# One level of Strassen's seven-product scheme for both products of the FFN in a post-norm transformer layer

## Chip, cores and metric

One Trainium2 chip, eight cores. Each core runs the same program on its own batch element (x is [8, 2048, 2048]); there is no traffic between cores. The metric is the device time of one execution in microseconds, of the slowest core.

## The reference

What matters of it:

```python
q, k, v = x @ Wq, x @ Wk, x @ Wv                     # [2048, 2048] for each batch element
scores = (q.T @ k) / sqrt(64)                        # attention over features: [2048, 2048]
attn = swapaxes(softmax(scores) @ v.T, 1, 2) @ Wo
x = layernorm(x + attn)
w1_q, w2_q = absmean_quant(w1), absmean_quant(w2)    # sign(w) where |w| >= 0.7 * mean|w|, else 0
h = gelu(x @ w1_q.T + b1)                            # w1 is [8192, 2048]
x = layernorm(x + h @ w2_q.T + b2)                   # w2 is [2048, 8192]
```

A quantized weight is -1, 0 or 1. The threshold needs the mean of |w| over all 16.8 million weights, so both matrices are read once for it and a second time to be quantized.

## The kernel before

The block size is 128; a tile of 2048 columns has 4 chunks of 512, one PSUM bank each (8 banks). Each engine has its own program and all order between engines is by semaphores, written out by hand.

The attention is reassociated into matrix products of 2048 x 2048 x 2048, 1024 matmuls of 128 x 128 x 512 each: G = x^T x (L294 to L330, about half by symmetry, with transposes), T (L333), scores (L363), softmax, B (L380), the M stage (L406 to L419) and the y stage (L433 to L454). ScalarE meanwhile sums |w| of w1 and w2 in 128 loads (`stat`, L700).

- **M stage** (L406): 16 row blocks of 4 results with 16 matmuls each. VectorE copies each result from PSUM to mm (L580). The y stage needs all of mm for its first result.
- **Y stage** (L433): for each of 16 token blocks s, 4 results; x_ft tile s is loaded by GpSimd (L224). VectorE adds the residual (L621), works out the layer norm (L633 to L645) and writes a bf16 copy xb, that TensorE transposes (`x2_transposes`, L422) and ScalarE copies into x2 (`x2_copy`, L719). GpSimd adds b2 to the f32 row (L226) and stores it to x2_h in HBM (L228).
- **First FFN product** (`h_mms`, L457): 64 feature blocks f, 4 chunks, 16 matmuls each: 4096 matmuls at L472. Banks 0 to 3 and 4 to 7 take turns. ScalarE does GELU on the four banks at once (L745) and stores the block to h_h in HBM (L748).
- **Quantization** (`quant`, L587): VectorE makes a mask w <= -t (L599), then (w >= t) - mask (L601). SyncE loads the f32 rows (`qload`, L244) into three buffers. The order is `qseq` (L162): w1 block f+2 beside product f, and 44 blocks of w2 spread between them; the other 20 behind. All of w2_q stays in SBUF as fp8, 128 KB of each partition.
- **Second FFN product** (L490 to L516): for each token block s, 64 K blocks x 4 chunks, 4096 matmuls at L502 and L513, h pieces of 512 KB read back from HBM (`hload`, L175). VectorE adds the residual row loaded from x2_h (L674), ScalarE sums squares (L757), VectorE normalizes (L690), ScalarE's queue stores y (L765). The last block is finished chunk by chunk.

The lines that the arithmetic of VectorE rests on are these:

```python
v.tensor_scalar(msk[:], qs[q % 3][:], thr[:, 2 + k:3 + k], None, op0=ALU.is_le)
v.drain()
v.scalar_tensor_tensor(dst[:], qs[q % 3][:], thr[:, k:k + 1], msk[:],
                       op0=ALU.is_ge, op1=ALU.subtract, saturate=False).then_inc(v_q, 1)
```

## Time and profile before

| | us |
|---|---|
| median of 2 runs | 3058.84 (3058.7 to 3058.98) |
| the profiled execution | 3059.49 |
| its span, slowest core | 3058.0 (the eight: 3055.2 to 3058.0) |

The span goes from the first to the last instruction of the slowest core; the execution's own time is 1.5 us longer. Matmul durations in the rows (379 ns) are latencies of pipelined instructions, so the pace of matmuls is read from the start of the first and of the last of a stretch. In a timeline row the columns are start, duration, engine, line, operation, tiles written <- read, shapes, count, and in brackets the idle time of that engine before it with what ended it. A group of matmuls in one row has its whole duration.

### The profile page before, as it was taken

The page shows a single profiled execution, that of the slowest core. Times are in us where ns is not written, and L with a number is a line of the kernel's source. Part 1 is how long each engine was busy: PE and PEld are TensorE (multiplying, and loading weights), DVE is VectorE, ACT ScalarE, POOL GpSimd, SP SyncE. Part 2 cuts the span into 40 slices and gives each one's busy share as a digit, 9 for nine tenths or more (in the row PEclk, how much of TensorE's full clock was granted, in tenths as well). Part 3 has the DMA queues.
Part 4 walks back from the last instruction along what each step waited for, and adds up shares of the span by engine and source line. Part 5 has one row for each costly group of instructions (what it writes and reads, how often), then busy time and mean ns, then how long its engine had stood idle before and what let it go on. Part 6 is the DMA issues. An engine that isn't in the chain of part 4 may idle for free.

```text
span 3058.0 us, 34229 instructions; the slowest of 8 cores (3055.2 to 3058.0 us)
## 1 busy us (share of the span) xinstructions
PE 3018.0 (99%) x14330; PEld 1381.1 (45%) x14330; DVE 889.3 (29%) x1155; ACT 526.4 (17%) x566; POOL 134.8 (4%) x133
## 2 busy tenths in 40 slices
PE   5999999999999999999999999999999999999998
PEld 2544444444444444444444444444444444444443
DVE  0221133321112255344443534444550100100101
ACT  0442033444310022211111111111000000000000
POOL 1000000000000043300000000000000000000000
PEclk9999999999999999999999999999999999999999
DMA  9887166688860167464544545455772222322320
GB/s 180 256 260 186 28 172 200 182 250 256 244 156 14 35 173 187 137 211 156 184 155 168 174 163 178 160 179 175 205 237 71 71 88 69 90 69 62 97 62 28
DMA packets 202232, 456.32 MB, mean 149 GB/s; under 512 B 140128, under 2 KB 140128, under 8 KB 161120
## 3 DMA queue, kind: packets, MB, share of 16 engines
q1 hardware_dynamic: 173856, 336.65, 35.0%
q0 software_dynamic: 16272, 67.15, 11.9%
q10 hardware_dynamic: 11952, 50.34, 4.1%
q8 instruction: 115, 1.88, 0.3%
q14 instruction: 37, 0.30, 0.0%
HBM read 437.35 MB, written 67.11 MB: 165 GB/s over the span
## 4 chain that ended last, share of the span: by engine, by line
PE 98%; DMA 2%; POOL 0%; another core or an unknown queue 0%; ACT 0%; DVE 0%; issue 0%; ACTq 0%; DVEq 0%; POOLq 0%
PE ps L472 29%; PE ps L502 27%; PE ps L444 7%; PE ps L416 7%; PE ps L386 7%; PE ps L374 7%; PE ps L355 7%; PE ps L324 3%; PE ps L513 2%; DMA xa<-x_tm 2%; PE ps L429 0%; POOL xa L197 0%; PE ps L317 0%; PE ps L299 0%
## 5 line engine op out<-in xcount | busy, mean ns | idle before, releaser
L502 PE MATMUL ps<-w2q,hp 128*128 128x512 fp8e4 x3840 | 829.0, 379 | 0.0
L502 PEld LDWEIGHTS ps<-w2q,hp 128*128 128x128 bf16 x3840 | 375.1, 98 | 453.7
L472 PE MATMUL ps<-x,w1qa 128*128 128x512 bf16 x2048 | 447.6, 379 | 0.0
L472 PE MATMUL ps<-x,w1qb 128*128 128x512 bf16 x2048 | 447.4, 379 | 0.0
L599 DVE TENSOR_SCALAR msk<-qs,thr 128x2048 bf16<-128x2048 f32 x128 | 164.6, 1286 | 499.9 <-PE ps L472 463.6
L472 PEld LDWEIGHTS ps<-x,w1qb 128*128 128x128 bf16 x2048 | 200.1, 98 | 241.9
L472 PEld LDWEIGHTS ps<-x,w1qa 128*128 128x128 bf16 x2048 | 199.9, 98 | 241.6
L702 ACT ACTIVATE sb<-sb 128x2048 f32<-128x2048 f32 x128 | 244.0, 1907 | 267.9 <-DMA sb<-w_t 267.9
L745 ACT ACTIVATE hst<-ps,b1s 128x2048 bf16<-128x2048 f32 x64 | 125.9, 1967 | 741.7 <-PE ps L472 741.6
L674 DVE SCALAR_TENSOR_TENSOR qs<-ps,qs 128x512 f32<-128x512 f32 x64 | 40.6, 688 | 690.3 <-PE ps L502 643.8
L444 PE MATMUL ps<-mm,xf 128*128 128x512 bf16 x1024 | 223.6, 379 | 0.0
L355 PE MATMUL ps<-wr,gg 128*128 128x512 bf16 x1024 | 221.2, 379 | 0.0
L416 PE MATMUL ps<-bm,wr 128*128 128x512 bf16 x1024 | 221.2, 379 | 0.0
L374 PE MATMUL ps<-tt,wr 128*128 128x512 bf16 x1024 | 221.2, 379 | 0.0
L386 PE MATMUL ps<-wr,pp 128*128 128x512 bf16 x1024 | 221.2, 379 | 0.0
L757 ACT ACTIVATE msk<-qs 128x512 bf16<-128x512 f32 x64 | 39.5, 618 | 816.9 <-DVE qs L674 816.8
L374 PEld LDWEIGHTS ps<-tt,wr 128*128 128x128 bf16 x1024 | 100.1, 98 | 121.0
L416 PEld LDWEIGHTS ps<-bm,wr 128*128 128x128 bf16 x1024 | 100.0, 98 | 121.0
L386 PEld LDWEIGHTS ps<-wr,pp 128*128 128x128 bf16 x1024 | 100.0, 98 | 121.0
L355 PEld LDWEIGHTS ps<-wr,gg 128*128 128x128 bf16 x1024 | 99.9, 98 | 120.6
L444 PEld LDWEIGHTS ps<-mm,xf 128*128 128x128 bf16 x1024 | 99.5, 98 | 117.4
L601 DVE SCALAR_TENSOR_TENSOR w2q<-qs,thr,msk 128x2048 fp8e4<-128x2048 f32 x64 | 150.5, 2352 | 4.8
(74 smaller groups left out, 1146.9 us busy)
## 6 DMA issues: line engine op xcount, KB each, us to landing
sb<-w_t SPq DMA_DIRECT2D x128, 1024.0 KB, 6.3
qs<-w_t SPq DMA_DIRECT2D x128, 1024.0 KB, 6.5
h_h<-hst ACTq DMA_DIRECT2D x64, 512.0 KB, 2.9
hp<-h_h SPq DMA_DIRECT2D x64, 512.0 KB, 4.8
xz<-x_tm SPq DMA_DIRECT2D x16, 1024.0 KB, 8.3
x_h<-xz POOLq DMA_DIRECT2D x16, 1024.0 KB, 4.7
qs<-x_h SPq DMA_DIRECT2D x16, 1024.0 KB, 8.4
y<-qs ACTq DMA_DIRECT2D x15, 1024.0 KB, 4.5
```

The costliest lines, as they stand in the source:

```text
L324: m = t.matmul(bank(i % 6)[:, lo - c * 512:512], xa[:, s * E + r * P:s * E + r * P + P], xa[:, s * E + lo:s * E + c * 512 + 512], start=(s ...
L355: m = t.matmul(ob, gg[:, k * E + i * P:k * E + i * P + P], wr[(4 * fc + k // 4) % 8][:, (k % 4) * 512:(k % 4) * 512 + 512], start=(k == 0) ...
L374: m = t.matmul(bank(4 * (e % 2) + c), wr[w % 8][:, k * P:k * P + P], tt[:, k * E + c * 512:k * E + c * 512 + 512], start=(k == 0), stop=(k ...
L386: m = t.matmul(bank(n % 8), pp[:, k * E + f * P:k * E + f * P + P], wr[w % 8][:, (k % 4) * 512:(k % 4) * 512 + 512], start=(k == 0), stop= ...
L416: m = t.matmul(bank(n % 8), wr[w % 8][:, k * P:k * P + P], bm[:, k * E + jc * 512:k * E + jc * 512 + 512], start=(k == 0), stop=(k == NB - 1))
L444: m = t.matmul(bank(n % 6), xf[s % 2][:, k * P:k * P + P], mm[:, k * E + jc * 512:k * E + jc * 512 + 512], start=(k == 0), stop=(k == NB - 1))
L472: m = t.matmul(bank(4 * (f % 2) + c), w1q[f % 2][:, k * P:k * P + P], x2[:, k * E + c * 512:k * E + c * 512 + 512], start=(k == 0), stop=( ...
L502: m = t.matmul(bank(4 * (s % 2) + c), hp[n % 8][:, (k % 16) * P:(k % 16) * P + P], w2q[k][:, c * 512:c * 512 + 512], start=(k == 0), stop= ...
L599: v.tensor_scalar(msk[:], qs[q % 3][:], thr[:, 2 + k:3 + k], None, op0=ALU.is_le)
L601: v.scalar_tensor_tensor(dst[:], qs[q % 3][:], thr[:, k:k + 1], msk[:], op0=ALU.is_ge, op1=ALU.subtract, saturate=False).then_inc(v_q, 1)
L702: a.activation(sb[i % 2][:], sb[i % 2][:], AF.Abs, accum_out=sacc[:, i:i + 1]).then_inc(a_st, 1)
L745: a.activation(hst[f % 2][:], ps[:, 2048 * (f % 2):2048 * (f % 2) + 2048], AF.Gelu, bias=b1s[:, f:f + 1]).then_inc(a_h, 1)
```

## The change

Both FFN products are split into 2 x 2 quadrants and computed by seven products of half size in each dimension (Winograd's order of sums, named P1 to P7).

- **First product.** 32 groups g in place of 64 blocks f. A group takes w1 blocks 2g and 2g+1 (one from each half of the features), and each product is 2 chunks x 8 matmuls: 112 matmuls for a group, 3584 in all. VectorE makes four sums of w1 quadrants for each group (`w1_sums`, bf16, 1024 columns), and once eight sums of x2 quadrants (`x2_sums`, 4096 columns each). The seven results go through VectorE: seven sums of a two-bank result with an f32 tile (ua, ub, uc, ud). ScalarE copies P1 out of PSUM and does GELU on four f32 tiles of 1024 columns. P4's banks need P7's eviction (U3), P3's banks P5's (U4); P1 of the next group needs its weight sums.
- **Sums of h.** GpSimd makes four sums of the quadrants of h for each group (`hsums`), behind its last GELU; ScalarE's queue then stores 14 pieces of the group to h_c.
- **w2.** Nothing of w2 stays in SBUF. VectorE quantizes a pair of w2 tiles into a staging buffer, GpSimd makes four sums of fp8 quadrants (`tsums`) and stores the seven operands to w2_c in HBM. 24 tiles are quantized in the M stage (two in each of the blocks i = 4 to 15), 8 in the y stage (s = 2 to 9), 30 in groups 1 to 30 of the first product and 2 in group 31. Staging is double up to pair 11 and single behind it; its second buffer shares memory with the third x_ft buffer, so x_ft tile 2 waits for the store of pair 11.
- **Second product.** Two halves of the tokens in 7 passes each; a pass is 4 quarters of K x 4 row blocks x 8 K blocks x 2 chunks = 256 matmuls, 3584 in all. Each quarter loads an operand of h (1 MB) and of w2 (1 MB) into one of five buffer pairs. VectorE adds the passes up in 8 f32 rows in SBUF; GpSimd adds x2 and b2 into them (the b2 sum in the y stage goes).
- **Thresholds.** The matmul with ones goes; each threshold's partial sums go through HBM (`spread`, two small DMAs), that of w2 first, and the first quantization comes when all statistics are there.

Its core, cut:

```diff
+        m_tiles = lambda i: range(2 * i - 8, 2 * i - 6) if i >= 4 else ()
+        y_tile = lambda s: 24 + s - 2 if 2 <= s < 10 else None
+        qseq = [(2, j) for j in range(32)] + [(1, 0), (1, 1)]
+        for g in range(NG):
+            qseq += [(1, 2 * g + 2), (1, 2 * g + 3)] if g + 1 < NG else [(2, 62), (2, 63)]
+            if 1 <= g < NG - 1:
+                qseq.append((2, 31 + g))
...
+        w_buf = lambda p: p % 2 if p < 12 else 0
...
+        h_order = lambda g: (("P1", "P2", "P5", "P7", "P6", "P4", "P3") if g == 0 else
+                             ("P1", "P6", "P7", "P5", "P2", "P4", "P3"))
...
+        f_order = ("P1", "P6", "P7", "P2", "P4", "P5", "P3")
...
+                def tsums(p):
+                    b = w_buf(p)
+                    q = lambda i: stg[b][:, i * H:i * H + H]
+                    g.wait_ge(v_q, q_of[(2, 2 * p + 1)] + 1)
+                    g.tensor_tensor(q(4), q(1), q(0), op=ALU.subtract, saturate=False).then_inc(g_t, 1)
+                    g.wait_ge(g_t, 4 * p + 1)
+                    g.tensor_tensor(q(5), q(3), q(4), op=ALU.subtract, saturate=False).then_inc(g_t, 1)
+                    g.wait_ge(g_t, 4 * p + 2)
+                    g.tensor_tensor(q(6), q(2), q(5), op=ALU.subtract, saturate=False).then_inc(g_t, 1)
+                    g.tensor_tensor(q(1), q(3), q(1), op=ALU.subtract, saturate=False).then_inc(g_t, 1)
+                    g.wait_ge(g_t, 4 * p + 4)
+                    g.dma_start(out=bass.AP(w2_c, p * H, [[NG * H, P], [P * NG * H, 7], [1, H]]),
+                                in_=stg[b][:]).then_inc(d_ws[b], 16)
...
+                g.wait_ge(d_ws[1], 16 * w_out(1, 11))
+                xfload(2)
...
+                def hsums(i):
+                    h = lambda k: hst[i % 2][:, k * H:k * H + H]
+                    s = lambda k: hss[:, k * H:k * H + H]
+                    g.wait_ge(a_h, 4 * i + 4)
+                    if i >= 1:
+                        g.wait_ge(d_ss, 16 * i)
+                    else:
+                        g.wait_ge(t_y, 64)
+                    g.tensor_tensor(s(0), h(1), h(3), op=ALU.add).then_inc(g_hs, 1)
+                    g.wait_ge(g_hs, 4 * i + 1)
+                    g.tensor_tensor(s(1), s(0), h(0), op=ALU.subtract).then_inc(g_hs, 1)
+                    g.wait_ge(g_hs, 4 * i + 2)
+                    g.tensor_tensor(s(2), h(2), s(1), op=ALU.subtract).then_inc(g_hs, 1)
+                    g.tensor_tensor(h(1), h(0), h(1), op=ALU.subtract).then_inc(g_hs, 1)
+                for i in range(NG):
+                    if i >= 1:
+                        hsums(i - 1)
+                    if i >= 2 and i % 2 == 0:
+                        tsums((31 + i) // 2)
+                tsums(31)
+                hsums(NG - 1)
...
-                    g.tensor_tensor(xz[s % 3][:], xz[s % 3][:], b2b[:], op=ALU.add).then_inc(g_b2, 1)
...
+                    for i in range(4):
+                        g.wait_ge(d_r2[i], 16 * (4 * hf // 2 + 1))
+                        g.tensor_tensor(xr[i][:], xr[i][:], b2b[:], op=ALU.add).then_inc(g_b2, 1)
+                    for i in range(4):
+                        g.wait_ge(g_b2, 8 * hf + i + 1)
+                        g.wait_ge(v_f, 4 * (7 * hf + 2) + i + 1)
+                        g.tensor_tensor(rr[0][i][:], rr[0][i][:], xr[i][:], op=ALU.add).then_inc(g_r, 1)
...
+                prior = {"P1": "11", "P6": "U2", "P7": "21", "P5": "12"}
+                own = {"P4": "U3", "P3": "U4"}
+                for g in range(1, NG):
+                    t.wait_ge(v_s, g + 1)
+                    for name in h_order(g):
+                        if name == "P2":
+                            t.wait_ge(a_c, g + 1)
+                        elif name in prior:
+                            t.wait_ge(v_u, u_cnt(g - 1, prior[name]))
                         else:
...
+                            t.wait_ge(v_u, u_cnt(g, own[name]))
+                        for c in range(2):
+                            product(g, name, c)
...
-                for f in range(2, NF):
-                    for c in range(4):
-                        h_mms(f, c)
...
+                for n in range(13):
+                    for kg in range(4):
+                        m = 4 * n + kg
+                        f_ready(m)
+                        for i in range(4):
+                            if kg == 0:
+                                if n > 0:
+                                    t.wait_ge(v_f, 4 * (n - 1) + i + 1)
+                                else:
+                                    t.wait_ge(v_u, u_cnt(NG - 1, ("11", "U2", "21", "12")[i]))
+                            last = f_mms(m, i, 0, 8, (0, 1))
...
                 def quant(q):
                     which, j = qseq[q]
-                    v.wait_ge(d_q[q % 3], 16 * (q // 3 + 1))
+                    g, b = j // 2, j % 2
                     if which == 1:
-                        if j >= 2:
-                            v.wait_ge(t_h, 5 if j == 2 else 4 * (j - 1))
-                        dst = w1q[j % 2]
-                    else:
-                        dst = w2q[j]
-                    k = which - 1
-                    if q >= 1:
-                        v.wait_ge(v_q, q)
-                    v.tensor_scalar(msk[:], qs[q % 3][:], thr[:, 2 + k:3 + k], None, op0=ALU.is_le)
-                    v.drain()
-                    v.scalar_tensor_tensor(dst[:], qs[q % 3][:], thr[:, k:k + 1], msk[:],
+                        if b == 0:
+                            if g == 0:
+                                v.wait_ge(d_ws[1], 16 * w_out(1, 11))
+                            elif g == 1:
+                                v.wait_ge(d_x2[1], 16 * 5)
+                                v.wait_ge(d_x2[2], 16 * 5)
+                            else:
+                                v.wait_ge(t_h, 7 * (g - 1))
+                        dst = pq[g % 2][b][:]
+                    else:
+                        w = w_buf(g)
+                        if b == 0 and w_out(w, g) > 1:
+                            v.wait_ge(d_ws[w], 16 * (w_out(w, g) - 1))
+                        dst = stg[w][:, b * 2 * H:b * 2 * H + 2 * H]
+                    k = 2 - which
+                    v.wait_ge(d_q[q % 2], 16 * (q // 2 + 1))
+                    v.tensor_scalar(dst, qs[q % 2][:], thr[:, 2 + k:3 + k], None, op0=ALU.is_le,
+                                    saturate=False if which == 2 else None)
+                    v.drain()
+                    v.scalar_tensor_tensor(dst, qs[q % 2][:], thr[:, k:k + 1], dst,
                                            op0=ALU.is_ge, op1=ALU.subtract, saturate=False).then_inc(v_q, 1)
...
+                def w1_sums(g):
+                    a, b, s = pq[g % 2][0], pq[g % 2][1], psum[g % 2]
+                    v.wait_ge(v_q, q_of[(1, 2 * g + 1)] + 1)
+                    if g == 0:
+                        v.wait_ge(t_y, 60)
+                    v.tensor_tensor(s[0][:], b[:, 0:H], b[:, H:2 * H], op=ALU.add)
+                    v.drain()
+                    v.tensor_tensor(s[1][:], s[0][:], a[:, 0:H], op=ALU.subtract)
+                    v.drain()
+                    v.tensor_tensor(s[2][:], a[:, H:2 * H], s[1][:], op=ALU.subtract)
+                    v.drain()
+                    v.tensor_tensor(b[:, 0:H], a[:, 0:H], b[:, 0:H], op=ALU.subtract).then_inc(v_s, 1)
...
+                        v.tensor_tensor(part(xt[0], 0), part(x2, 8192), part(x2, 0), op=ALU.subtract
+                                        ).then_inc(v_xt, 1)
...
+                def next_pair(g):
+                    quant(q_of[(1, 2 * g + 2)])
+                    quant(q_of[(1, 2 * g + 3)])
+                for g in range(NG):
+                    if 1 <= g < NG - 1:
+                        next_pair(g)
+                    elif g == NG - 1:
+                        quant(q_of[(2, 62)])
+                        quant(q_of[(2, 63)])
+                    v.wait_ge(t_h, h_cnt(g, "P6"))
+                    v.wait_ge(a_c, g + 1)
+                    if g >= 1:
+                        v.wait_ge(a_h, a_cnt(g - 1, "12"))
+                    else:
+                        v.wait_ge(d_x2[0], 16 * 6)
+                    v.tensor_tensor(ub[:], two(h_bank["P6"]), ua[:], op=ALU.add).then_inc(v_u, 1)
+                    v.wait_ge(t_h, h_cnt(g, "P7"))
+                    v.wait_ge(v_u, u_cnt(g, "U2"))
+                    v.tensor_tensor(uc[:], two(h_bank["P7"]), ub[:], op=ALU.add).then_inc(v_u, 1)
+                    if 1 <= g < NG - 1:
+                        quant(q_of[(2, 31 + g)])
+                    v.wait_ge(t_h, h_cnt(g, "P5"))
+                    v.wait_ge(v_u, u_cnt(g, "U3"))
+                    v.tensor_tensor(ud[:], two(h_bank["P5"]), uc[:], op=ALU.add).then_inc(v_u, 1)
+                    v.tensor_tensor(ub[:], two(h_bank["P5"]), ub[:], op=ALU.add).then_inc(v_u, 1)
+                    v.wait_ge(t_h, h_cnt(g, "P2"))
+                    v.wait_ge(v_u, u_cnt(g, "U2"))
+                    v.tensor_tensor(ua[:], two(h_bank["P2"]), ua[:], op=ALU.add).then_inc(v_u, 1)
+                    if g == 0:
+                        next_pair(0)
+                    if g + 1 < NG:
+                        w1_sums(g + 1)
+                    v.wait_ge(t_h, h_cnt(g, "P4"))
+                    v.wait_ge(v_u, u_cnt(g, "22"))
+                    v.tensor_tensor(uc[:], two(h_bank["P4"]), uc[:], op=ALU.add).then_inc(v_u, 1)
+                    v.wait_ge(t_h, h_cnt(g, "P3"))
+                    v.wait_ge(v_u, u_cnt(g, "U4"))
+                    v.tensor_tensor(ub[:], two(h_bank["P3"]), ub[:], op=ALU.add).then_inc(v_u, 1)
...
+                def hstore(g):
+                    a.wait_ge(g_hs, 4 * g + 4)
+                    a.dma_start(out=bass.AP(h_c, g * 512, [[NG * 512, P], [P * NG * 512, 8], [1, 512]]),
+                                in_=hst[g % 2][:]).then_inc(d_hs[g % 2], 16)
+                    a.dma_start(out=bass.AP(h_c, 8 * P * NG * 512 + g * 512,
+                                            [[NG * 512, P], [P * NG * 512, 6], [1, 512]]),
+                                in_=hss[:]).then_inc(d_ss, 16)
```

## Rows read from the trace of the kernel before

**Rows 1.** The page: busy time, and TensorE and its clock in 40 slices.
```profile
PE 3018.0 (99%) x14330; PEld 1381.1 (45%) x14330; DVE 889.3 (29%) x1155; ACT 526.4 (17%) x566; POOL 134.8 (4%) x133
...
PE   5999999999999999999999999999999999999998
...
PEclk9999999999999999999999999999999999999999
```

**Rows 2.** The page: chain that ended last, by engine and by line.
```profile
PE 98%; DMA 2%; POOL 0%; another core or an unknown queue 0%; ACT 0%; DVE 0%; issue 0%; ACTq 0%; DVEq 0%; POOLq 0%
PE ps L472 29%; PE ps L502 27%; PE ps L444 7%; PE ps L416 7%; PE ps L386 7%; PE ps L374 7%; PE ps L355 7%; PE ps L324 3%; PE ps L513 2%; DMA xa<-x_tm 2%; PE ps L429 0%; POOL xa L197 0%; PE ps L317 0%; PE ps L299 0%
```

**Rows 3.** Windows of core 4: B, M, y, first and second FFN product.
```profile
core 4: us, PE busy (x) PEld busy (x) DVE busy (x) ACT busy (x) POOL busy (x), PEclk, DMA share, GB/s
629.00:851.00 222.00, 222.00 (x1031) 100.44 (x1030) 44.29 (x64) 88.47 (x90) 10.06 (x19) 1.00 0.86 247
851.00:1050.00 199.00, 199.00 (x924) 90.09 (x923) 40.33 (x60) 6.01 (x6) 3.70 (x7) 1.00 0.24 57
1050.00:1290.00 240.00, 240.00 (x1305) 116.63 (x1304) 113.39 (x260) 64.74 (x65) 89.12 (x45) 1.00 0.58 159
1290.00:2188.00 898.00, 898.00 (x4162) 406.44 (x4161) 404.87 (x223) 127.17 (x65) 1.48 (x2) 1.00 0.52 173
2188.00:3058.00 870.00, 860.74 (x3988) 389.35 (x3986) 133.25 (x287) 47.44 (x147) 0.00 (x0) 1.00 0.32 92
```

**Rows 4.** Timeline: first matmuls of both FFN products, and the last result's eviction.
```profile
1279.58 7.07 PE L472 MATMUL ps<-x,w1qa 128*128 128x512 bf16 x32
...
2164.52 35.78 PE L502 MATMUL ps<-w2q,hp 128*128 128x512 fp8e4 x165
...
3048.84 0.69 DVE L674 SCALAR_TENSOR_TENSOR qs<-ps,qs 128x512 f32<-128x512 f32 x1 [13.11 <-PE ps L513]
```

**Rows 5.** Timeline: VectorE beside GpSimd's sum in the y stage, two places.
```profile
1124.38 1.28 DVE L599 TENSOR_SCALAR msk<-qs,thr 128x2048 bf16<-128x2048 f32 x1
1124.62 5.41 POOL L226 TENSOR_TENSOR xz<-xz,b2b 128x2048 f32<-128x2048 f32 x1 [6.47 <-DVE xz L645]
1125.76 6.42 DVE L601 SCALAR_TENSOR_TENSOR w1qa<-qs,thr,msk 128x2048 bf16<-128x2048 f32 x1
1130.59 0.58 POOL L228 DMA_DIRECT2D x_h<-xz  x1 [0.56 <-POOL xz L226]
...
1200.53 4.51 POOL L226 TENSOR_TENSOR xz<-xz,b2b 128x2048 f32<-128x2048 f32 x1 [8.84 <-DVE xz L645]
...
1200.90 0.68 DVE L621 SCALAR_TENSOR_TENSOR xz<-ps,xz 128x512 f32<-128x512 f32 x1
```

**Rows 6.** Timeline: GELU and two quantizations in the first FFN product.
```profile
1405.11 1.97 ACT L745 ACTIVATE hst<-ps,b1s 128x2048 bf16<-128x2048 f32 x1 [11.85 <-PE ps L472]
1405.13 1.29 DVE L599 TENSOR_SCALAR msk<-qs,thr 128x2048 bf16<-128x2048 f32 x1 [6.28 <-PE ps L472]
1406.49 2.35 DVE L601 SCALAR_TENSOR_TENSOR w1qa<-qs,thr,msk 128x2048 bf16<-128x2048 f32 x1
...
1408.95 1.29 DVE L599 TENSOR_SCALAR msk<-qs,thr 128x2048 bf16<-128x2048 f32 x1
1410.32 2.35 DVE L601 SCALAR_TENSOR_TENSOR w2q<-qs,thr,msk 128x2048 fp8e4<-128x2048 f32 x1
```

**Rows 7.** Groups by line and shape: count, then busy us, mean ns and idle before.
```profile
L534 DVE COPY gg<-ps 128x1024 bf16<-128x1024 bf16 x8 | 5.4, 681 | 0.0
```

**Rows 8.** Timeline: end of the y stage, last eviction and last norm.
```profile
1278.96 0.69 DVE L621 SCALAR_TENSOR_TENSOR xz<-ps,xz 128x512 f32<-128x512 f32 x1 [2.76 <-PE ps L444]
...
1282.02 0.16 DVE L606 TENSOR_TENSOR s2t<-ns 128x1 f32<-128x1 f32 x1 [2.11 <-ACT xb L730]
...
1284.90 1.34 DVE L645 TENSOR_SCALAR xz<-xz,rstd,mr 128x2048 f32<-128x2048 f32 x1
```

**Rows 9.** Timeline: end of the weight statistics; a copy of mm at block 4.
```profile
866.92 1.91 ACT L702 ACTIVATE sb<-sb 128x2048 f32<-128x2048 f32 x1 [5.79 <-DMA sb<-w_t]
...
893.35 0.69 DVE L580 CAST mm<-ps 128x512 bf16<-128x512 f32 x1 [2.76 <-PE ps L416]
```

**Rows 10.** DMA issues: KB each, median us from issue to landing.
```profile
x_h<-xz POOLq DMA_DIRECT2D x16, 1024.0 KB, 4.7
...
xf<-x_ft POOLq DMA_DIRECT2D x16, 512.0 KB, 8.3
```

655 lines of the change are left out of this document (412 added, 243 removed).

## Prediction

> **What bounds the kernel now.** I read the page's busy shares and slices first: TensorE is busy 99% of the span, VectorE 29%, GpSimd 4%, and TensorE's granted clock is full in every slice [rows 1]. Then the chain of work that ended last: 98% of it is TensorE, and two lines hold 56%, L472 (first FFN product) and L502 (second) [rows 2]. Then the windows, one for each stage: in the first product (1290 to 2188) TensorE fills the window, VectorE has 404.9 of 898 us and GpSimd next to nothing [rows 3]. So today only fewer matmuls shorten the kernel, and what may take their place is VectorE, whose work the change multiplies. The first product's matmuls run from 1279.6 to 2164.5, 884.9 us; the second's from there to the last result at 3048.8, 884.3 us [rows 4]. With 4096 matmuls in each that is 0.216 us for one. The sum is made against the profiled execution: 3059.5 us, span 3058.0 us; it lies 0.7 us over the median of the runs.
>
> **What goes.** Seven products of half size for eight: 3584 matmuls for each FFN product in place of 4096. 512 x 0.216 = 110.5 us less in each, 221 in all, if TensorE stays the bound.
>
> **Second product.** 14 passes of 256 matmuls, 55.3 us each. A quarter of a pass (13.8 us) needs two loads of 1 MB, so 150 GB/s, with five buffers ahead; 247 GB/s was carried under full matmuls [rows 3]. VectorE evicts 4 x 1024 columns in a pass (about 5 us). GpSimd's row sums, 4.51 us for 2048 columns [rows 5], come to 18 to 40 us a pass, each inside the pass ahead of its reader. The first pass needs the last stored quarter of K only 41 us after its start; last eviction, GELU, four GpSimd sums, store and load are some 25 us. The tail keeps its form. I take the full -110.5 (bounds: -113 and -95).
>
> **First product: TensorE and VectorE alone.** It becomes 32 groups of 112 matmuls, 24.2 us each. VectorE has in each group three quantizations: 1.29 us for the mask, 2.35 for the compare, 3.8 from start to start with a wait on its own result that the new code drops [rows 6]: 3.75. Seven sums of a two-bank PSUM result with an SBUF tile: 512 columns take 0.68 [rows 5], 512 more add 0.53 at one a clock, so 1.22, with the gap 1.25. Four weight sums of 1024 bf16: no row has that form. The nearest is a copy of 1024 bf16, 0.68, two columns a clock [rows 7]; the other end is one column a clock, 1.22 by the row of 512. I take 0.75 with the gap, as type and width match. So 11.2 + 8.75 + 3.0 = 23.0 us, 95% of a group: alone, it would just fit.
> The Trainium skill, "VectorE: DVE Perf Modes", section on the perf-mode tier table, gives a bf16 tensor_tensor in SBUF 1224 ns at 2048 columns; a weight sum would be about 0.65 to 0.7 us by it (an estimate).
>
> **First product: GpSimd beside it.** GpSimd gets four sums of h quadrants in every group and four sums of w2 quadrants in every second, 1024 columns each, bf16 and fp8. The row for its sum is 4.51 us at 2048 f32 [rows 5]. Half the columns: 2.26 us if the cost goes by columns, 1.13 in bf16 if by bytes, 4.5 if most of it is fixed. I take 2.26: VectorE's compare takes the same time to an fp8 as to a bf16 tile, so by columns is the nearer picture.
> The Trainium skill, "GPSIMD Engine Reference", section on side-by-side cycle accounting, puts a two-input sum at about 2.6 cycles an element on each core; 1024 columns would be 2.2 us by it whatever the type (an estimate).
>
> What this does to VectorE stands in [rows 5]. At 1124.62 a GpSimd sum is issued while the mask runs (to 1125.66); it ends at 1130.03, 4.37 us after the mask. The compare behind it, 2.35 us alone, shows 6.42 and ends at 1132.18, 2.15 us after the sum. So mask, compare and GpSimd sum take turns, a whole instruction at a time, and a handover saves some 0.17 us. An eviction from PSUM beside the same kind of sum (1200.90) keeps its 0.68: it runs free. The weight sums read two SBUF tiles as the compare does; I let them take turns too.
> The Trainium skill, "SBUF — State Buffer", section on the shared port pair, has the same as a rule: an exclusive lock, taken by issue order, against VectorE instructions in a two-port mode or with two SBUF inputs. It speaks against the offload to GpSimd here: by it half of what leaves VectorE's queue comes back as waiting. This trace's 6.42 against 2.35 agrees.
>
> One group, counted from E, the end of the last eviction of the group before. GELU frees the h sums at E+1.35 (half of 1.97 us [rows 6] and the gaps). VectorE has two quantizations there, four instructions; the first three GpSimd sums fall between these (one that needs its forerunner starts 0.56 later [rows 5]) and hold VectorE 3 x 2.26 = 6.8 us; the fourth lies under two evictions. Seven handovers give back 1.2. Odd group: 23.0 + 6.8 - 1.2 = 28.6 us. In an even group the w2 sums come behind the third quantization: the first and part of the second lie under three evictions, the rest holds the weight sums by 1.5 + 2 x 2.26 = 6.0, less 1.0 of handovers: 33.6. Mean 31.1 against TensorE's 24.2. Bounds: what takes turns is 3 x 3.64 + 4 x 0.68 + 6 x 2.26 = 27.2 us a group, less than which it can't be if they do; with nothing overlapped it is 23.0 + 13.6 = 36.6. TensorE then waits for the weight sums and for banks, up to 6 us in an even group; should its clock fall there to 1.2 GHz, the 5 us that product P6 is ahead of its eviction cover that.
>
> Opening: VectorE makes eight sums of x2 (4096 bf16: 2.2 us each at two columns a clock, 4.3 at one). One stands ahead of the last norm, in the 2.1 us that VectorE waits there for ScalarE; seven stand behind it. From the last eviction of y (1278.96) to the end of that norm is 7.3 us [rows 8], so the sums end 22.5 us behind the last matmul of y; from there five evictions, two quantizations, four weight sums and two evictions, 19.3 us, put E of group 0 at 41.6 (TensorE alone: 24.2). Thirty groups: 933. Group 31 has no weight sums, and TensorE ends 22.6 us after its start. 41.6 + 933 + 22.6 = 997 against 884.9: **+112 us**, where matmuls alone would give -110.5.
>
> **Stages ahead of it.** M stage, 13.8 us for a row block: two w2 tiles are quantized in each of the last twelve blocks, and their four GpSimd sums take turns with them: 7.3 + 9.0 - 1.4 and gaps, about 15.3 us. VectorE falls 3.4 us behind in the second block of these and 1.5 in each of the next nine, 17 in all; the quantizations of block 14 then end 8.3 + 17 us behind its matmuls, 11.5 behind those of block 15, and the last copies of mm, which the y stage needs, come behind them: +12 (0 if a GpSimd sum is under 1.5 us, 25 without handovers). The weight statistics end at 868.9, ahead of the first quantization at about 894 [rows 9]. x_ft tile 2 can load only when the stage's last w2 sums are stored: two quantizations in turns, four sums 11 us, store 4.7, load 8.3 [rows 10] end 51 us behind the M stage's last matmul; it is used at 41: +10 (0 with short sums). Y stage: a w2 pair waits until the one staging buffer is stored, some 17 us after its forerunner, and costs VectorE 5 us in two blocks; bank and transpose slack (about 8 us) takes most of it: +6 (0 to 12). The b2 sum that goes was hidden. The two threshold spreads and the added issues on SP have most of a stage to spare: 0.
>
> **Sum.** 3059.5 - 110.5 + 112 + 12 + 10 + 6 = 3089, say **3090 us** (A); its own range 3040 to 3150. The gain of the second product is eaten in the first.
>
> **Rivals.**
> B, the GpSimd sums are short (1.13 us). Odd groups 23.0 + 3.4 - 0.9 = 25.5, even 27.0; stage 41.6 + 788 + 21 = 850, -35; upstream +3: 3059.5 - 35 - 110.5 + 3 = **2917**. For it: no row shows a bf16 sum on GpSimd. Against: it would have to go by bytes.
> C, no turns in these forms. TensorE bounds: 39 + 31 x 24.2 = 789, -96; **2856**. For it: in the old code the two met in only two places. Against: all three forms of [rows 5] appear again.
> E, turns, but with the sums nearly all under evictions, 27.3 us a group: 884, **2975**. Against: the h sums are released exactly at the quantizations.
> D, slower: VectorE's bf16 sums run at one column a clock. With VectorE as the bound, weight sums and x2 sums are on the path: 30 x 4 x 0.47 + 8 x 2.1 = 73 us more, **3163**. It decides from about 1.0 us a weight sum on. For it: the compare, with two SBUF inputs, runs at one a clock; against: one of its inputs is f32.
>
> **Chances.** A 0.46, B 0.24, C 0.12, D 0.10, E 0.08. A measurement of this kernel tells about 2% (61 us) from no change, so the bounds are 2998 and 3120. Faster: B, C and most of E, 0.42. Slower: D and the upper part of A, 0.22. Within 2%: 0.36. The range of 2895 to 3155 holds A, B, E and the lower half of D and leaves out C; the likeliest case's own stands at the sum.
>
> **What would show it.** VectorE over 90% busy in the first product and TensorE with idle time there; the stage near 997 us; compares of 4.6 us among those of 2.35; GpSimd sums of 2.3 us and more; TensorE's idle time at P1, P4 and P3 released by VectorE; even groups 5 us longer than odd; the second product 774 us long with no wait. The forecast is wrong if GpSimd sums are near 1 us, if compares keep 2.35 beside them, if the weight sums take 1.2, or if the second product waits for loads.

## The result, and the profile after

The changed kernel takes 3057.0 us (median), the kernel before 3059.3 beside it: a ratio of 0.9982, interval 0.9974 to 0.9990. That is no change within 2%, though a gain of about 0.2% by the interval; the forecast was a kernel 31 us slower, so its sign was wrong too. Some executions of both ran disturbed (one die at a lower clock): they stand in these two medians, while the ratio and every time given below leave them out. The profiled execution of after is 3056.1 us with a span of 3054.5 (core 6).

The page of after: busy time, TensorE and its granted clock in 40 slices, then the chain by engine. They answer to [rows 1, 2].
```profile
PE 2835.6 (93%) x13114; PEld 1287.2 (42%) x13304; DVE 1519.2 (50%) x1475; ACT 570.4 (19%) x570; POOL 913.8 (30%) x445
...
PE   6999999999999689978888888888879999999998
...
PEclk9999999999999899989999999999999999999999
...
PE 65%; DMA 14%; DVE 10%; DVEq 5%; issue 2%; ACT 2%; POOL 1%; SPq 0%; ACTq 0%; POOLq 0%
```
The windows of after (core 6), cut at the stages: M, y, first and second FFN product. They answer to [rows 3], where the first product's window showed VectorE 404.87 of 898.
```profile
819.00:1076.00 257.00, 223.44 (x1007) 100.95 (x1026) 141.04 (x111) 22.04 (x22) 110.03 (x65) 0.94 0.80 205
1076.00:1319.00 243.00, 237.12 (x1240) 114.53 (x1265) 155.87 (x279) 58.93 (x60) 74.42 (x59) 0.98 0.82 238
1319.00:2263.00 944.00, 810.91 (x3528) 354.12 (x3598) 915.77 (x556) 184.76 (x165) 538.65 (x205) 0.96 0.56 180
2263.00:3054.00 791.00, 776.76 (x3584) 351.22 (x3584) 114.81 (x214) 39.72 (x56) 153.73 (x44) 0.99 0.54 196
```
TensorE no longer fills the first product's window (810.9 of 944); VectorE does, 97% of it. By the starts of each stage's first matmul (before: 824.0, 1045.0, 1279.6, 2164.5; after: 819.2, 1075.9, 1319.0, 2263.4):

| stretch | before | after | difference | predicted |
|---|---|---|---|---|
| up to the M stage | 824.0 | 819.2 | -4.8 | 0 |
| M | 221.0 | 256.7 | +35.7 | +12 |
| y | 234.6 | 243.1 | +8.5 | +16 |
| first product | 884.9 | 944.4 | +59.5 | +112 |
| second product to the span's end | 893.5 | 791.1 | -102.4 | -110.5 |
| span | 3058.0 | 3054.5 | -3.5 | +29.5 |

So a gain of 102 us in the second product was given back by the stages before it. The -4.8 ahead of the M stage isn't put down to anything here: that start lies between 817.8 and 824.0 over all cores and kernels of this study. A stretch also differs between the cores of one execution. In after the M stage takes 242.5 to 256.7 us on the eight cores (median 249.1), the first product 942.9 to 946.7; the table has the slowest core.

VectorE's timeline in the first product of after: one group with no w2 sums (from 1713.68 to 1740.64) and the weight sums of the groups on both sides of it. The compares (L797) and masks (L794) answer to [rows 6].
```profile
1704.38 1.54 DVE L806 TENSOR_TENSOR pqs<-pq 128x1024 bf16<-128x1024 bf16 x1
1705.99 2.33 DVE L808 TENSOR_TENSOR pqs<-pqs,pq 128x1024 bf16<-128x1024 bf16 x1
...
1713.68 1.28 DVE L794 TENSOR_SCALAR pq<-qs,thr 128x2048 bf16<-128x2048 f32 x1
1715.04 2.35 DVE L797 SCALAR_TENSOR_TENSOR pq<-qs,thr,pq 128x2048 bf16<-128x2048 f32 x1
1717.31 3.15 DVE L794 TENSOR_SCALAR pq<-qs,thr 128x2048 bf16<-128x2048 f32 x1
1720.53 4.05 DVE L797 SCALAR_TENSOR_TENSOR pq<-qs,thr,pq 128x2048 bf16<-128x2048 f32 x1
...
1726.96 2.77 DVE L794 TENSOR_SCALAR stg<-qs,thr 128x2048 fp8e4<-128x2048 f32 x1
...
1736.23 0.69 DVE L808 TENSOR_TENSOR pqs<-pqs,pq 128x1024 bf16<-128x1024 bf16 x1
```
GpSimd's timeline in the same stretch: w2 sums (L249 to L254), then the h sums (L307 to L312).
```profile
1701.21 2.01 POOL L249 TENSOR_TENSOR stg<-stg 128x1024 fp8e4<-128x1024 fp8e4 x1 [3.66 <-DVE stg L797]
...
1715.23 4.15 POOL L307 TENSOR_TENSOR hss<-hst 128x1024 bf16<-128x1024 bf16 x1 [3.56 <-ACT hst L1084]
1719.52 2.92 POOL L309 TENSOR_TENSOR hss<-hss,hst 128x1024 bf16<-128x1024 bf16 x1
1722.58 3.99 POOL L311 TENSOR_TENSOR hss<-hst,hss 128x1024 bf16<-128x1024 bf16 x1
1726.54 2.12 POOL L312 TENSOR_TENSOR hst<-hst 128x1024 bf16<-128x1024 bf16 x1
```
The two engines take turns. The h sum issued at 1715.23 meets a compare that began at 1715.04, and shows 4.15 in place of 2.12 alone; the next mask shows 3.15 in place of 1.28, the next compare 4.05 in place of 2.35, the last mask 2.77. Together VectorE is held 1.87 + 1.70 + 1.49 = 5.06 us in this group, so without GpSimd it would be 26.96 - 5.06 = 21.9. The third sum (from 1722.58) lies for the most part under two evictions, which keep their 1.21 and 1.23, and holds nothing more. In the group beside w2 sums the weight sums are held too (1.54, 2.33, 2.33 in place of 0.68 and 0.69). The starts of the last eviction of each group (L942) are 26.95 and 31.11 us apart, in turn, through the whole stage: mean 29.03, and 24.2 would be TensorE alone.

### The profile page after: what moved, and what is told of

The parts are those of the page before. It is cut to its first block, busy times and chain, and to the rows that moved or that the text cites. A ratio compares the mean times of both kernels' runs of the same rounds, so it can differ in the third digit from the quotient of the medians.

```text
span 3054.5 us, 33491 instructions; the slowest of 8 cores (3031.8 to 3054.5 us)
## 1 busy us (share of the span) xinstructions
PE 2835.6 (93%) x13114; PEld 1287.2 (42%) x13304; DVE 1519.2 (50%) x1475; ACT 570.4 (19%) x570; POOL 913.8 (30%) x445
## 3 DMA queue, kind: packets, MB, share of 16 engines
q0 software_dynamic: 23952, 96.51, 15.5%
## 4 chain that ended last, share of the span: by engine, by line
PE 65%; DMA 14%; DVE 10%; DVEq 5%; issue 2%; ACT 2%; POOL 1%; SPq 0%; ACTq 0%; POOLq 0%
PE ps L663 25%; PE ps L614 17%; PE ps L534 7%; PE ps L515 7%; DMA sb<-w_t 7%; PE ps L602 6%; PE ps L484 3%; DVEq L807 3%; DMA qs<-w_t 2%; DVEq L796 2%; ACT sb L1030 2%; DMA xa<-x_tm 2%; DVE pqs L808 1%; DVE pqs L810 1%; DVE ua L932 1%
## 5 line engine op out<-in xcount | busy, mean ns | idle before, releaser
L663 PE MATMUL ps<-wb,ha 128*128 128x512 fp8e4 x3584 | 776.8, 380 | 7.1 <-DMA ha<-h_c 5.6
L663 PEld LDWEIGHTS ps<-wb,ha 128*128 128x128 bf16 x3584 | 351.2, 98 | 432.6 <-issue 11.9
L614 PE MATMUL ps<-x,pq 128*128 128x512 bf16 x1003 | 258.4, 413 | 92.9 <-DVE pq L812 85.1
L602 PE MATMUL ps<-mm,xf 128*128 128x512 bf16 x1000 | 225.0, 383 | 24.1 <-DVE mm L820 18.2
L614 PE MATMUL ps<-xt,pq 128*128 128x512 bf16 x1005 | 232.0, 381 | 5.6 <-DVE uc L923 4.6
L614 PE MATMUL ps<-xt,pqs 128*128 128x512 bf16 x1002 | 230.0, 379 | 1.6 <-ACT x L1049 0.5
L307 POOL TENSOR_TENSOR hss<-hst 128x1024 bf16<-128x1024 bf16 x32 | 105.7, 3303 | 347.5 <-DMA h_c<-hss 257.4
L614 PEld LDWEIGHTS ps<-x,pq 128*128 128x128 bf16 x1024 | 104.8, 104 | 241.0 <-issue 145.0
L797 DVE SCALAR_TENSOR_TENSOR pq<-qs,thr,pq 128x2048 bf16<-128x2048 f32 x64 | 199.5, 3117 | 5.5 <-issue 0.9
L797 DVE SCALAR_TENSOR_TENSOR stg<-qs,thr,stg 128x2048 fp8e4<-128x2048 f32 x64 | 176.9, 2764 | 5.2 <-issue 0.4
L794 DVE TENSOR_SCALAR stg<-qs,thr 128x2048 fp8e4<-128x2048 f32 x64 | 143.8, 2248 | 71.3 <-DMA qs<-w_t 48.3
L1112 ACT ACTIVATE sqd<-rr 128x2048 bf16<-128x2048 f32 x15 | 28.6, 1910 | 694.8 <-DVE rr L947 673.9
```

What stands on the lines that cost most here:

```text
L307: g.tensor_tensor(s(0), h(1), h(3), op=ALU.add).then_inc(g_hs, 1)
L602: m = t.matmul(bank(n % 6), xf[s % 3][:, k * P:k * P + P], mm[:, k * E + jc * 512:k * E + jc * 512 + 512], start=(k == 0), stop=(k == NB - 1))
L614: m = t.matmul(bank(h_bank[name] + c), w1_op(g, name, k), x2_op(name, k, c), start=(k == 0), stop=(k == 7))
L663: mmi = t.matmul(bank(2 * i + c), ha[m % 5][:, k * 512 + i * P:k * 512 + i * P + P], wb[m % 5][:, k * H + c * 512:k * H + c * 512 + 512], ...
L794: v.tensor_scalar(dst, qs[q % 2][:], thr[:, 2 + k:3 + k], None, op0=ALU.is_le, saturate=False if which == 2 else None)
L797: v.scalar_tensor_tensor(dst, qs[q % 2][:], thr[:, k:k + 1], dst, op0=ALU.is_ge, op1=ALU.subtract, saturate=False).then_inc(v_q, 1)
```

## The experiments

Kernels that were run once are given with that time; four carry an interval. "Stage" is the first product, from its first matmul to the first of the second product, unless the text says otherwise.

**Sums made short.** In three kernels GpSimd's sums work on 16 columns in place of 1024 from the second group on (of w2: from the third pair), so most of what they form is left out; everything else, waits and stores, stays.
```
 h sums:   s(0), h(1), h(3)  ->  s(0)[:, 0:n], h(1)[:, 0:n], h(3)[:, 0:n]   (four sums, n = 1024 if i < 1 else 16)
 w2 sums:  q(4), q(1), q(0)  ->  q(4)[:, 0:n], q(1)[:, 0:n], q(0)[:, 0:n]   (four sums, n = 1024 if p < 2 else 16)
```
First the h sums alone:

> The four GpSimd sums of h are cut to 16 columns from group 1 on; waits, stores and all else stay (the values of h that the second product reads are wrong in three of its seven operands). Theory 1 (GpSimd's sums and VectorE's quantizations and weight sums take turns): odd groups fall from 27.0 us to TensorE's 24.2, even ones keep the w2 sums' holds of about 5 us; the stage falls by about 100 us, from 944 to 845, and the kernel to about 2950. Theory 2 (VectorE's own added work is the bound, the sums beside it cost nothing): under 10 us off the stage's 944, about 3050. Theory 3 (the stores of h behind the sums hold ScalarE and so VectorE): the stores stay, so nearly nothing changes either.

Then the w2 sums alone:

> The four GpSimd sums of w2 are cut to 16 columns from the third pair on; stores stay (four of the seven w2 operands are wrong). Theory 1: even groups become like odd ones, 27.0 us; the stage falls by about 60 us to 885, M and y stages by about 10 together; kernel about 2985. Theory 2: no change over 10 us.

Then both:

> Both kinds of GpSimd sums cut to 16 columns (second product computes with wrong sums). Theory 1: every group at TensorE's 24.2 us (VectorE alone needs about 21.9); stage about 790 us, kernel about 2890; compares all at 2.35 us. Theory 2: stage stays over 930.

Measured: without h sums 2940.6 us, stage 834.5; without w2 sums 2972.6, stage 876.7, M stage 233.1; without both 2898.6, stage 799.2, M stage 236.9. In the last every compare was back at 2.35 (groups by line and shape, 1400 to 2100 us of the kernel without sums; answer to L797's 3117 and 2764 ns on the page of after):
```profile
L799 DVE SCALAR_TENSOR_TENSOR pq<-qs,thr,pq 128x2048 bf16<-128x2048 f32 x56 | 131.7, 2351 | 4.9 <-issue 0.9
L796 DVE TENSOR_SCALAR pq<-qs,thr 128x2048 bf16<-128x2048 f32 x56 | 71.6, 1279 | 0.0
```
GpSimd's sums cost the stage 944.4 - 799.2 = 145 us, though in after VectorE stands idle for only 28 of the 944 us: it isn't that it waits for their results, it is their company that costs.
Two of these times hold something else as well. Without w2 sums and without both, TensorE's granted clock was 0.81 in the first 95 us of the y stage on two cores, the slowest among them, and the y stage took 255 us there and 234.5 to 237.1 on the other six; the span of those six is 2866 to 2884 us without both sums and 2926 to 2957 without w2 sums. The stage times aren't touched by it.

**The threshold's write.** In the M stage of after SyncE writes the 128 partial sums of w1's threshold, 4 bytes a partition, to HBM and reads them back spread. SyncE's queue, then VectorE:
```profile
968.03 0.39 SPq L349 DMA_DIRECT2D thr_h<-wacc  x1
986.90 0.33 SPq L352 DMA_DIRECT2D tb<-thr_h  x1
```
```profile
1002.86 1.28 DVE L794 TENSOR_SCALAR stg<-qs,thr 128x2048 fp8e4<-128x2048 f32 x1 [18.16 <-DMA qs<-w_t]
```
The write took 18.9 us, from its issue to that of the read, which waits for it, and VectorE then stood 18.2 us for the next load of w2, which is behind both in the queue. Was it the queue? The second spread moved from SyncE to ScalarE:
```
-                    if i == 9:
-                        spread(1)          # SyncE
+                a.wait_ge(v_acc, 2)        # ScalarE, behind the last stat
+                a.dma_start(out=bass.AP(thr_h, P, ...), in_=wacc[:, 1:2]).then_inc(d_th, 16)
+                a.wait_ge(d_th, 48)
+                a.dma_start(out=tb[:], in_=bass.AP(thr_h, P, ...)).then_inc(d_th, 16)
```


> The second threshold's two small DMAs are issued by ScalarE's queue behind the weight statistics instead of by SyncE between the loads of w2. In the trace the loads stand still for 18.9 us between the small write (968.0) and the small read (986.9). Theory 1 (the queue of loads waits for that write): VectorE's wait of 18.2 us for qs goes, the M stage is 14 to 18 us shorter, kernel about 3040. Rival (the loads are late for bandwidth, the write only happened to lie there): under 4 us of change.

Measured: 3057.2 us, ratio 0.9998 (0.9986 to 1.0009), M stage 256.3: no gain, so the theory that the order in that queue is what costs the time fell. ScalarE's queue in that run:
```profile
951.89 0.35 ACTq L1045 DMA_DIRECT2D thr_h<-wacc  x1
982.03 0.33 ACTq L1047 DMA_DIRECT2D tb<-thr_h  x1
```
The write took 30.1 us there, and loads of w2 on SyncE's queue were late beside it (VectorE waited 14.8 and 11.0 us). So the write itself, and the read with it, goes next: the threshold comes from a matmul with ones, as in the kernel before.
```
-                    if i == 9:
-                        spread(1)
+                        t.matmul(bank(7)[:, 0:2], tb[:], wacc[:], start=True, stop=True).then_inc(t_thr, 1)   # y stage, n == 3; tb holds ones
-                threshold(1)
+                        v.tensor_scalar(thr[:, 1:2], bank(7)[:, 1:2], INV_N, C07, ...)                          # s == 0
```


> The threshold of w1 is formed as in the kernel before, by one small matmul with a tile of ones in the y stage; the write of 128 values to HBM and the spread read of them go out of the M stage (that of w2's threshold stays). Everything else is as in the changed kernel. Theory 'the small write': in the M stage VectorE waited 18.2 us for a load of w2 while that write was in flight, on SP's queue and also when it was issued from ScalarE's, so it is the write itself that holds the loads; without it the M stage takes about 240 us in place of 256.7 and the kernel about 3040. Rival 'the staging stores': the loads are late because the packed stores of w2's products (6.5 us each) and the loads of the weights share the queues; then the M stage stays within 5 us of 256.7 and the kernel within 6 us of 3057.

Measured: 3047.0 us; the M stage took 242.5 in place of 256.7. The theory is right for 14.2 us of the stage by the slowest cores, for 11.0 by the medians of the eight (249.1 and 238.1). The kernel gained 10, not 17: on this run's slowest core the y stage was 8 us longer.

**The sums on VectorE.** Same kernel, with w2's and h's sums in VectorE's order; GpSimd only issues the stores.
```
-                    g.tensor_tensor(s(0), h(1), h(3), op=ALU.add) ...            # four of h, four of w2
+                    v.tensor_tensor(s(0), h(1), h(3), op=ALU.add) ...            # h(g-1) behind the two w1 tiles of group g,
+                                                                                  # w2 behind each odd w2 tile
```


> As the run with the threshold by a matmul, and all sums of h and of w2 are formed by VectorE in its own order (those of w2 behind the quantization of each odd tile, those of h behind the quantizations of the next pair of w1 tiles), GpSimd only issues the transfers. Nothing is left out. Theory 'turns': VectorE's own work without GpSimd beside it was 21.9 us a group by its rows (three quantizations at 3.63, seven evictions at 1.14, four weight sums at 0.77); the four sums of w2 every second group at 0.77 add 1.5 on average and the four of h 3.1, if they take what the weight sums take: 26.5 a group in place of 29.0, stage about 870 and kernel about 2970. Rival 'VectorE's sums at one column a clock' (2 x the price, as the bf16 sums with both operands elsewhere might go): 21.9 + 9.3 = 31.2 a group, kernel about 3100. Rival 'order': the sums stand ahead of evictions that TensorE waits for, and the stage stays at 940 for other waits, kernel about 3040.

Measured: 2978.1 us, stage 896.7. It was run again:

> The kernel of the run with all sums on VectorE once more, for an interval: 2978 as before, ratio to the kernel before 0.973; with the direct first product's 2972.8 this tells whether seven products in the first product, with the sums on VectorE, are worth anything: if the two are within 0.5%, they are not.

There it gave 2982.9 us (median), ratio **0.9750** (0.9733 to 0.9768), stage 896.1. VectorE's sums, of h and of w2, in the first of the two profiles:
```profile
1706.24 0.68 DVE L903 TENSOR_TENSOR hss<-hst 128x1024 bf16<-128x1024 bf16 x1
...
1715.24 1.22 DVE L782 TENSOR_TENSOR stg<-stg 128x1024 fp8e4<-128x1024 fp8e4 x1
```
A bf16 sum takes 0.69, an fp8 one 1.22. Groups are 24.64 and 29.98 us apart. The mean group is 27.3 where 26.5 was expected: the expectation had priced the fp8 sum as the bf16 one, and (1.22 - 0.69) x 4 in every second group is 1.1 us a group; the stage took 896.7 where 870 was expected. That the kernel lay only 8 us over its expected 2970 is luck: against the run that it builds on, the y stage was 14 us shorter and the second product, which waits for nothing here (782.5), 6 us, and the expectation had neither.

**Who is held, and by what.** Two kernels on that. With w2's sums on VectorE, h's sums stay on GpSimd, and the first, the second and the fourth wait for a point in VectorE's order (cut; the store of h also moves behind another GELU):
```
+                    g.wait_ge(v_q, q_of[(1, 2 * n + 3)] + 1)   # before the first
+                    g.wait_ge(v_q, q_of[(2, 31 + n)] + 1)      # before the second
+                    g.wait_ge(v_s, n + 2)                      # before the fourth
```


> As the run with the threshold by a matmul, but w2's sums are VectorE's, and h's sums stay on GpSimd and start only where VectorE is at evictions and not at compares: the first behind the second quantization of a group, the second and third behind the third quantization, the fourth behind the weight sums; the store of h goes behind the GELU of the third block. Nothing is left out. Theory 'only compares and sums with both inputs in SBUF are held, evictions are not': 21.9 + 1.5 = 23.4 a group for VectorE and at most 2.1 of hold for the one sum that can still fall on the weight sums, so 24.2 (TensorE alone) to 26, stage 780 to 835, kernel 2880 to 2935. Rival 'evictions are held as well': each of the four sums (2.12) holds evictions, 23.4 + 8.5 = 31.9, kernel about 3120.

Measured: 3113.6 us, slower than both kernels and near the rival's time, but not for the rival's reason. Groups by line and shape, 1400 to 2200 us of it:
```profile
L305 POOL TENSOR_TENSOR hss<-hst 128x1024 bf16<-128x1024 bf16 x25 | 57.5, 2301 | 327.3 <-DMA h_c<-hss 327.3
L314 POOL TENSOR_TENSOR hst<-hst 128x1024 bf16<-128x1024 bf16 x26 | 55.4, 2131 | 144.9 <-DVE pq L829 144.9
L961 DVE TENSOR_TENSOR uc<-ps,uc 128x1024 f32<-128x1024 f32 x25 | 30.5, 1218 | 0.0
L812 DVE TENSOR_TENSOR stg<-stg 128x1024 fp8e4<-128x1024 fp8e4 x12 | 35.8, 2984 | 0.9
```
Evictions keep 1.21 to 1.22, and the sums that lie beside them (L314) 2.13. Two of VectorE's four w2 sums (fp8, two SBUF inputs) showed 2.98 and 2.95 in place of 1.22. So evictions aren't held, and the 1036 us of this stage must come from the schedule's own waits. GpSimd's first sum of a group stood 327 us in all for the store of the sums before it, VectorE 89 us for loads of w2, and TensorE 144 us for evictions. How these hang together, and what each carries, isn't shown.

In the other, which is the changed kernel but for this, GpSimd has the same number of instructions on the same tiles, but they only write, and are shorter (0.95 us alone):
```
-                    g.tensor_tensor(s(0), h(1), h(3), op=ALU.add) ...   # and three more
+                    g.memset(s(k), 0.0) ...                             # k = 0, 1, 2, and h(1)
```


> The changed kernel with the four sums of h on GpSimd replaced by four memsets of the same tiles (so the packed sums of h are zeros and the products with them are left out of the result); the sums of w2 stay, waits and stores stay. Theory 'a GpSimd instruction that reads SBUF takes turns with VectorE's compares': a memset only writes, so no compare is held by it and the stage is that of the run with short h sums, 834 us, kernel about 2945; a compare beside a memset shows 2.35. Rival 'any GpSimd instruction holds them': stage between 834 and 944 by the memset's own duration, compares beside a memset between 2.35 and 4.05.

Measured: 2938.6 us, stage 831.7. Groups by line, 1400 to 2100 us of it, then GpSimd's and VectorE's timeline at one place:
```profile
L794 DVE SCALAR_TENSOR_TENSOR pq<-qs,thr,pq 128x2048 bf16<-128x2048 f32 x55 | 129.3, 2352 | 4.8 <-issue 0.9
L791 DVE TENSOR_SCALAR pq<-qs,thr 128x2048 bf16<-128x2048 f32 x55 | 81.6, 1484 | 0.0
...
1699.86 3.81 POOL L308 MEMSET hss<- 128x1024 bf16 x3 [19.51 <-DMA h_c<-hss]
...
1702.86 2.35 DVE L794 SCALAR_TENSOR_TENSOR pq<-qs,thr,pq 128x2048 bf16<-128x2048 f32 x1
```
No compare beside a memset is held (55 at a mean of 2352 ns, where the sums made it about 3180), while masks are, a little: 1484 ns against 1279 alone. That the memsets are short isn't the reason: a compare that took turns with one would show up to 0.95 more, and none does. So a compare is held by GpSimd's reading, a mask by its writing too.
The Trainium skill, "SBUF — State Buffer", section "Who interferes with whom", draws this line: an instruction with two SBUF inputs contends only with a GpSimd one that reads SBUF, one in a two-port mode with any, and one with a single SBUF input outside those modes with none. This trace agrees in all three: 2352 ns for the compare beside memsets, 1484 for the mask (2048 columns in 1279 ns alone, which would be such a mode), 1.22 us for the eviction beside sums.

**Only h's sums moved.** As the kernel with all sums on VectorE, but w2's stay with GpSimd.

> As the run with the threshold by a matmul, with only h's sums moved to VectorE; w2's sums stay on GpSimd behind the quantization of each odd tile, where three evictions, the weight sums and two more evictions follow on VectorE. Nothing is left out. Theory 'only SBUF-to-SBUF work is held': the even groups pay the hold of w2's sums on the weight sums as in the changed kernel (4.2 us a pair of groups) in place of VectorE's own 5.3, so 24.6 and 28.8 in turn, mean 26.7, stage about 874 and the kernel about 12 us under the run with all sums on VectorE, 2966. Rival 'equal': a sum costs VectorE as much held as done, and the kernel is within 5 us of 2978.

Measured: 2990.1 us, ratio 0.9772 (0.9751 to 0.9793), stage 895.2, where all sums on VectorE had 2982.9, 0.9750 and 896.1 beside it. The gain of 12 us that the theory promised isn't there. The intervals overlap and the stages are equal within 1 us, so "equal" fits better, though the 7 us between the times are a little over its 5. VectorE beside the w2 sums:
```profile
1729.71 1.21 DVE L937 TENSOR_TENSOR ua<-ps,ua 128x1024 f32<-128x1024 f32 x1
1730.85 1.54 DVE L791 TENSOR_TENSOR pqs<-pq 128x1024 bf16<-128x1024 bf16 x1
1732.46 2.34 DVE L793 TENSOR_TENSOR pqs<-pqs,pq 128x1024 bf16<-128x1024 bf16 x1
```
The even group is 28.78, as expected, but the odd one 25.40 in place of 24.64. TensorE waited for these weight sums, and its next matmuls ran slowly:
```profile
1730.62 3.62 PE L599 MATMUL ps<-x,pqs 128*128 128x512 bf16 x16
1738.23 6.09 PE L599 MATMUL ps<-x,pq 128*128 128x512 bf16 x16 [3.99 <-DVE pq L797]
```
Sixteen matmuls took 6.09 us behind a pause of 3.99, at a granted clock of 0.57, where sixteen took 3.62 at 1.00 ahead of it; VectorE then waited 0.69 us for a product in the next group.

**Seven products in the second FFN product alone.** The first is direct, 64 matmuls a group in four blocks, GELU straight from PSUM:
```
-                    for name in h_order(g):                      # seven products of 8 k
+                    for i, (a, b) in enumerate(h_order):         # four of 16 k
+                        t.wait_ge(a_h, 4 * (g - 1) + i + 1)
```
With it go the sums of x2 and of w1 and the tiles ua to ud; all w2 tiles are quantized in the first product, two a group, and VectorE forms the sums of w2 and of h.

> Only the second product goes by the seven-product scheme; the first is formed directly, four blocks of 128 by 1024 for each pair of w1 tiles (64 matmuls in place of 56 a group), with no sums of x2 or of w1, GELU straight from PSUM. All 64 tiles of w2 are quantized beside the first product (two a group), their sums and those of h are VectorE's, and both thresholds come from one small matmul in the y stage, so that the M and y stages are those of the kernel before. Nothing is left out. Theory 'the second product gives what its matmuls give, the first took it back': M and y as before (221 and 235, [rows 4]), VectorE in a group 4 x 3.63 + 4 x 1.30 + 4 x 0.77 = 22.8 us of sums and quantizations beside 27.7 of TensorE, so the first product stays at the 885 of the kernel before and the second at 782: 3058.8 - 102 = 2957, range 2945 to 2975. Rival 'loads': four loads of 1 MB and the stores of the packed sums (2.7 MB) a group are more than the queues carry in 27.7 us; then a group takes 31 or more and the kernel 3060. Rival 'the second product gains from something in the first' (a wait for the last packed stores of h and w2, later here, since the last w2 sums are formed in the last group): 10 to 20 us more, 2970 to 2980.

Measured: 2972.8 us (median), ratio **0.9705** (0.9682 to 0.9729), the fastest version here. M stage and y stage in its timeline: 221.0 and 234.5, as the kernel before. Its windows of the first and second product, then VectorE and SyncE's queue between the two:
```profile
1277.00:2169.90 892.90, 886.51 (x4118) 400.98 (x4114) 682.54 (x510) 147.26 (x133) 29.65 (x32) 1.00 0.94 245
2169.90:2972.00 802.10, 776.60 (x3584) 351.33 (x3584) 122.78 (x222) 39.69 (x56) 146.23 (x41) 0.99 0.63 194
...
2168.35 2.35 DVE L691 SCALAR_TENSOR_TENSOR stg<-qs,thr,stg 128x2048 fp8e4<-128x2048 f32 x1
...
2171.05 0.33 SPq L333 DMA_DIRECT2D wb<-w_c  x1
2171.42 0.42 SPq L336 DMA_DIRECT2D ha<-h_c  x1
```
TensorE fills the first window at full clock; it is 8 us over the kernel before. With the DMA engines 94% busy VectorE stood 182 us for loads of w2, and TensorE 6.3 us for a quantization of w1 behind them. TensorE then waits 15.5 us for the first operand of h. That operand is of the first eight groups and was stored long before; its load goes only behind the last quantization of w2, which ends at 2170.70, and lands 14 us after its issue. In the changed kernel that quantization ends 11 us ahead of the second product, and the load has come in time. So the rival "loads" holds for 8 us. The rival of a wait holds for about 10 (15.5 where the forecast's 102 had 5.6 of such a wait in it), but it is a wait for a load behind the last quantization and not for the last stores. Less 2 us of an earlier start, that is the 16 us by which 2957 was missed.

## Why the forecast was off, step by step

**The step that failed is the sum of the first product**, and in it the terms "11.2 + 8.75 + 3.0 = 23.0 us" for VectorE alone and 28.6 and 33.6 us for an odd and an even group, "Mean 31.1". The mechanism was right: turns of whole instructions, evictions running free, VectorE as the bound; only the sum that lies under two evictions is the third of an odd group and not the fourth. The sizes were each a little high. VectorE alone took 21.9: three quantizations at 3.63 from start to start (3.75 was put), seven evictions at 1.14 (1.25), four weight sums at 0.77 or less (0.75). The hold in an odd group was 5.06 where 5.6 was put, in an even one 9.2 where 10.6 was: GpSimd's bf16 sum is 2.12 and its fp8 sum 2.00, not 2.26, and dependent sums follow after 0.14 us, not 0.56. That is 2.1 us a group, and 30 groups of it are 62 us (871 measured, 933 put). Opening (1319.0 to the end of group 0's last eviction at 1365.4: 46.4 for 41.6) and last group (from the end of group 30's at 2236.3 to 2263.4: 27.1 for 22.6) took 9 back. So +59.5 where +112 stood. The lesson is in the leverage: an error of 7% in a term that repeats 30 times is 62 us, twice the 30 us that the whole forecast was about, and enough to turn its sign.

**The total missed by less than its parts.** The first product was put 52.5 us too high and the y stage 7.5, the M stage 23.7 too low and the second product 8.1; with the -4.8 ahead of them that leaves 33. That the errors are of both signs is luck.

**M stage, +12 put, +35.7 measured.** "The two threshold spreads ... 0" was the wrong step: a write of half a KB took 18.9 us and cost 14.2 on the slowest cores, 11.0 by the medians, shown by taking it and its read out. The rest hangs for the most part on the w2 sums, which were priced at the +12: with these short and the write still in, the stage is 233.1 and 236.9 on the slowest cores, 12 and 16 us over the kernel before, which is about what the write costs. Without the write the stage is nearly the same whichever engine forms these sums: 242.5 with GpSimd's and 241.4 with VectorE's on the slowest cores, 238.1 and 236.9 by the medians. Loads of w2 came late as well, with the DMA engines at 80%, and VectorE, in order, stands for them with the copies of mm behind; what that adds wasn't tried.

**y stage, +16 put, +8.5 measured.** The wait for x_ft tile 2 was there, 4.4 us where 10 was put. Most of the other 4.1 are slow matmuls, which no term had: behind the pauses of 18.2 us at the start of the stage and of 4.4 TensorE's granted clock was 0.50 and 0.60 for some 4 us each. The +6 for the waits of w2 pairs left no trace in TensorE's waits.

**Second product, -110.5 put, -102.4 measured**, within the bounds given. TensorE stood 5.6 us for an operand of h 19.5 us into it, which the forecast held to be covered, and its matmuls took 776.8 us for the forecast 774, with the clock at 0.50 in the 4 us behind that pause. Where nothing waited, in the three kernels with h's sums on VectorE and seven products in both, this stretch is 782.5 us: -111, what the matmuls alone promise.

**Rivals.** Short GpSimd sums (B) are out: 2.12 us. No turns (C) is out by the held compares, but its price was near: with the sums short the six cores without the low clock took 2866 to 2884 us (C: 2856, with no loss in the M stage, where these still lost 10 to 17). Sums under evictions (E, 2975) was the time that moving them reached, by another way. VectorE's sums at one column a clock (D) is out for bf16, 0.69; it holds for fp8, 1.22, which no step had asked.

**What the change is worth in parts.** Second product alone: 0.9705. Both, with the sums on VectorE: 0.9750, and the two intervals don't overlap. Seven products save TensorE 110 us in the first product, and VectorE's seven evictions, weight sums and quantizations take it all: that stretch is 896 us with the sums on VectorE, 885 in the kernel before. In the version with the direct first product it is 908 with the wait at its end, 12 us more, but there all of w2 is quantized in it, so its M and y stages take 455.5 us together, as before, against 480.9. The faster version wins by those stages. In the changed kernel as it stands GpSimd's company and the threshold's write take the second product's gain as well.

## What to carry to other kernels

Before a product count is cut, price the engine that evicts: here 7 evictions and 8 to 12 sums a group moved the bound from TensorE (27.7 us) to VectorE (24.6 to 31.1 us), so a 12.5% cut of matmuls paid nothing in the product with quantizations beside it and nearly all it promised (102 of 110.5, 111 where no load was late) in the one without. Work handed to GpSimd isn't free when VectorE does mask, compare or two-tile sums at the time: a bf16 sum of 1024 columns cost 2.12 us there and held VectorE about 1.7, where VectorE does it in 0.69. Where a term repeats 30 times, find its size to a few per cent, or let the range carry it.

## What was not expected of the hardware

A write of 4 bytes from each of 128 partitions to HBM took 18.9 us, from its issue to the issue that waits for it, in a stage with the DMA engines at 80%, and 30.1 us from another queue, with VectorE standing 11 to 18 us for loads of 1 MB (median 5.7 us) beside it. VectorE's sum of two fp8 tiles takes 1.22 us for 1024 columns, that of two bf16 tiles 0.69. And GpSimd's memsets leave a compare at 2352 ns but stretch masks to 1484.
